# Dropout, adjacency product and layer norm: a first load of u in two pieces, a final store in two halves

**Profiler page.** How to read it: one execution, slowest core, us unless ns; L and a number is a source line. 1 busy time by engine, 2 the same in 40 slices (tenths; PEclk the granted TensorE clock), 3 DMA queues, 4 the chain that set the end, 5 groups by cost and what they waited for, 6 DMA issues and landing times.

```text
span 647.8 us, 6290 instructions
## 1 busy us (share of the span) xinstructions
PE 505.6 (78%) x2906; PEld 215.9 (33%) x2906; DVE 39.8 (6%) x48; ACT 37.8 (6%) x56; POOL 0.7 (0%) x6
## 2 busy tenths in 40 slices
PE   0286988786879788876978788797689787997796
PEld 0032333333334333332433333233234233322255
DVE  4910000000000000000000000000000000000000
ACT  0000010001001000100000010001001000100001
POOL 0000000000000000000000000000000000000000
PEclk9997989889889889989899989798989798999999
DMA  9999999999999999999999999999999999999995
GB/s 356 437 435 434 435 420 419 437 435 443 438 431 429 419 434 437 440 437 428 425 428 440 437 437 431 425 425 440 441 434 437 416 431 427 426 430 424 432 420 226
DMA packets 11962, 274.90 MB, mean 424 GB/s; under 512 B 1584, under 2 KB 2992, under 8 KB 4784
## 3 DMA queue, kind: packets, MB, share of 16 engines
q1 hardware_dynamic: 10224, 272.63, 97.9%
q10 hardware_dynamic: 1728, 2.10, 0.9%
HBM read 272.63 MB, written 2.10 MB: 424 GB/s over the span
## 4 chain that ended last, share of the span: by engine, by line
DMA 72%; PE 27%; SPq 1%; issue 0%; ACT 0%; DVE 0%
DMA adj_ring<-adj_tiles 61%; PE acc L177 25%; DMA adj_ring<-adj_wide 5%; DMA adj_ring<-adj_single 5%; PE acc L199 1%; SPq L128 0%; SPq L129 0%; PE z L185 0%; PE z L191 0%; PE z L207 0%; SPq L136 0%; SPq L131 0%; ACT sq L282 0%; ACT std L285 0%; DVE y L318 0%
## 5 line engine op out<-in xcount | busy, mean ns | idle before, releaser
L177 PE MATMUL acc<-adj_ring,xd 128*64 128x384 f32 (+1 forms) x2560 | 473.1, 530 | 135.8 <-DMA adj_ring<-adj_tiles 126.8
L177 PEld LDWEIGHTS acc<-adj_ring,xd 128*64 128x64 f32 x2560 | 189.8, 146 | 413.0 <-issue 249.7
L306 DVE TENSOR_REDUCE sq_sum<-sq 128x6 f32<-128x384 f32 (+1 forms) x10 | 5.7, 566 | 574.0 <-ACT sq L268 574.0
L266 ACT COPY aggT<-acc 128x384 f32<-128x384 f32 (+1 forms) x10 | 4.9, 490 | 420.0 <-PE acc L177 420.0
L266 ACT ACT_TABLE_LOAD x9 | 11.5, 1283 | 161.1 <-DMA out<-y 160.0
L199 PE MATMUL acc<-adj_ring,xd 128*64 128x128 f32 x248 | 15.0, 276 | 1.9 <-DMA adj_ring<-adj_single 1.9
L199 PEld LDWEIGHTS acc<-adj_ring,xd 128*64 128x64 f32 x248 | 13.3, 137 | 4.0 <-DMA adj_ring<-adj_single 3.6
L271 ACT ACT_TABLE_LOAD x9 | 11.5, 1283 | 0.2
L185 PE MATMUL z<-xc,ident 128*128 (+1 forms) x20 | 9.3, 549 | 1.2 <-DMA adj_ring<-adj_wide 1.2
L191 PEld LDWEIGHTS z<-ident,aggT 128*128 128x128 f32 x62 | 7.7, 191 | 3.3 <-ACT aggT L266 3.2
L191 PE MATMUL z<-ident,aggT 128*128 128x128 f32 x62 | 8.7, 277 | 0.0
(11 more groups left out here) (20 smaller groups left out, 8.9 us busy)
## 6 DMA issues: line engine op xcount, KB each, us to landing
adj_ring<-adj_tiles SPq DMA_DIRECT2D x36, 6144.0 KB, 32.3
adj_ring<-adj_wide SPq DMA_DIRECT2D x16, 2048.0 KB, 31.8
adj_ring<-adj_single SPq DMA_DIRECT2D x2, 1536.0 KB, 38.5
xd<-u SPq DMA_DIRECT2D x4, 512.0 KB, 7.2
xc<-x SPq DMA_DIRECT2D x4, 512.0 KB, 7.9
out<-y ACTq DMA_DIRECT2D x9, 192.0 KB, 18.5
adj_ring<-adj_single SPq DMA_DIRECT2D x1, 1152.0 KB, 34.8
adj_ring<-adj_single SPq DMA_DIRECT2D x1, 1024.0 KB, 36.8
```

Of the source, the lines that this page charges most:

```text
L177: last = nc.tensor.matmul(acc[h * D:(h + 1) * D, 0:width], xd[:, first + b, :], adj_ring[:, col:col + width], start=(first + b == 0), stop ...
L266: nc.scalar.copy(aggT[:, 0:width], acc[:, 0:width]).then_inc(acc_copied, 1)
L306: nc.vector.tensor_reduce(sq_sum[:, 0:cb], sq[:, 0:cb], AX.X, ALU.add).then_inc(sq_summed, 1)
```

**Old kernel.**

| | before |
|---|---|
| median of 3 runs | 649.68 us (649.59 to 649.77) |
| profiled execution, its own time | 649.56 us |
| span of its profile | 647.8 us |
| PE busy | 505.6 us (78%) |
| ACT, DVE busy | 37.8 us, 39.8 us (6% each) |
| bytes moved, mean rate | 274.90 MB, 424 GB/s |
| chain that ended last | DMA 72%, PE 27%, SPq 1% |

**Reference program.**

```python
keep = (u >= P_DROP).astype(x.dtype)
x_drop = x * keep / (1.0 - P_DROP)
x = _layernorm(x + jnp.matmul(adj, x_drop), axis=-1)   # (v - mean) / sqrt(var + 1e-5)
```

**Patch.** The load of the first part of u is issued as two transfers, of partitions 0 to 15 and of 16 to 127, each with a semaphore; VectorE waits for both and for x. The store of the last row is issued by ScalarE for partitions 0 to 63 and by SyncE for 64 to 127, and each waits for its own half.

```diff
@@ -39,6 +39,7 @@
 LOADS = [MAIN + WIDE_TILES, MAIN + WIDE_TILES + len(SINGLE_LOADS[0])]
 XPARTS = 4
 XB = ROWS // XPARTS
+FIRST = 16
 P_DROP = 0.1
 EPS = 1e-5
 
@@ -91,6 +92,7 @@
         z1 = [bank(f"z1_{i}") for i in range(2)]
 
         x_loaded = [sem(f"x_loaded{i}") for i in range(XPARTS)]
+        first_loaded = sem("first_loaded")
         adj_loaded = [sem(f"adj_loaded{i}") for i in range(SLOTS)]
         last_loaded = [sem(f"last_loaded{i}") for i in range(PLACES)]
         tile_used = sem("tile_used")
@@ -118,6 +120,7 @@
         y1_ready = sem("y1_ready")
         out_stored = sem("out_stored")
         last_stored = sem("last_stored")
+        half_stored = sem("half_stored")
 
         block = ctx.enter_context(nc.Block())
 
@@ -125,7 +128,12 @@
         def _(sp):
             for i in range(XPARTS):
                 part = slice(i * XB * D, (i + 1) * XB * D)
-                sp.dma_start(xd_flat[:, part], u_rows[:, part]).then_inc(x_loaded[i], 16)
+                if i == 0:
+
+                    sp.dma_start(xd_flat[0:FIRST, part], u_rows[0:FIRST, part]).then_inc(first_loaded, 16)
+                    sp.dma_start(xd_flat[FIRST:P, part], u_rows[FIRST:P, part]).then_inc(x_loaded[i], 16)
+                else:
+                    sp.dma_start(xd_flat[:, part], u_rows[:, part]).then_inc(x_loaded[i], 16)
                 sp.dma_start(xc_flat[:, part], x_rows[:, part]).then_inc(x_loaded[i], 16)
             for s in range(SLOTS):
                 sp.dma_start(adj_ring[:, s * SLOT:(s + 1) * SLOT], adj_tiles[s]).then_inc(adj_loaded[s], 16)
@@ -161,6 +169,10 @@
                                  ).then_inc(last_loaded[n % PLACES], 16)
                     first += P * size
                     n += 1
+
+            sp.wait_ge(y1_ready, 2)
+            sp.dma_start(out_rows[D:P, SINGLE_ROW[1] * D:ROWS * D], y1[1][D:P, :]).then_inc(half_stored, 16)
+            sp.wait_ge(half_stored, 16)
 
         @block.gpsimd
         def _(pool):
@@ -285,7 +297,9 @@
             nc.scalar.activation(std1[i][:, :], sq_sum1[i][:, :], ACT.Sqrt,
                                  scale=1.0 / D, bias=eps[:, :]).then_inc(std1_ready, 1)
             act.wait_ge(y1_ready, i + 1)
-            act.dma_start(out_rows[:, SINGLE_ROW[i] * D:(SINGLE_ROW[i] + 1) * D], y1[i][:, :]).then_inc(last_stored, 16)
+            rows = P if i == 0 else D
+            act.dma_start(out_rows[0:rows, SINGLE_ROW[i] * D:(SINGLE_ROW[i] + 1) * D],
+                          y1[i][0:rows, :]).then_inc(last_stored, 16)
 
         @block.scalar
         def _(act):
@@ -324,6 +338,8 @@
             nc.vector.tensor_tensor(fold[:, :], ident[:, 0:D], ident[:, D:P], ALU.add).then_inc(fold_ready, 1)
             for i in range(XPARTS):
                 part = slice(i * XB * D, (i + 1) * XB * D)
+                if i == 0:
+                    dve.wait_ge(first_loaded, 16)
                 dve.wait_ge(x_loaded[i], 32)
                 nc.vector.tensor_scalar(xd_flat[:, part], xd_flat[:, part], P_DROP, 1.0 / (1.0 - P_DROP),
                                         ALU.is_ge, ALU.mult).then_inc(mask_ready, 1)
```

**Outcome.** New time over old: 1.0017, so close to no change.

The kernel after the change took 650.51 us (median of 21 runs, 650.13 to 650.90), the kernel before 649.37 us in the runs beside it (649.19 to 649.77). The ratio is 1.0017, 95% interval 1.0011 to 1.0024: 1.14 us slower. The profiled execution of after took 650.38 us with a span of 648.6 us. It is 0.13 us under its median, as the profiled execution of before (649.56 us) is 0.19 us above its own, so the two traces show 0.8 us of the 1.14.

A forecast was written before the change was run, and what follows sets the result against it. The prediction took loads to bound the kernel, with the change touching only the stream's two ends. It summed 649.68 - 0.15 (start) - 0.1 (end) to about 649.4 us, range 648.8 to 650.0.

The forecast's parts named there:

- within 0.2%: Whole kernel: a time within 0.2% of the kernel before, chance 0.88; faster by more 0.07, slower by more 0.05.
- Both terms of the sum: Start and end of the load stream: minus 0.15 us at the start and minus 0.1 us at the end.
- The bound: Middle stretch: loads bound the kernel, with a DMA share of 1.05 and 452 GB/s.
- must go through unchanged: From start to end: the stream runs at its own rate, so a shift at the start reaches the end unchanged.
- The start: First load of u: if issue time goes by partitions, up to 0.34 us earlier; half the gain taken, minus 0.15 us.
- The other side: First load of u: if an issue is a fixed cost, its bulk is issued 0.44 us later, some 0.2 us lost.
- The end: Last row's store: two halves on two queues shorten the issue, and the 32 KB a little; minus 0.1 us.
- can shorten the issue by at most 0.17 us: Last row's store: two halves on two queues save at most 0.17 us of ScalarE's 0.34 us issue.
- The prediction's slower side: Both ends: fixed issue cost loses 0.2 us, two stores with two waits end 0.3 us later, for 650.2 us.
- VectorE's longer wait: Start: waiting for both pieces of u costs nothing, since VectorE waits for both and x anyway.

**Why the prediction was wrong.**

The kernel became 1.14 us slower (649.37 to 650.51 us), where 0.28 us faster was forecast. It stayed within 0.2%, which had the largest chance, but beyond the range, and the direction was wrong. Both terms of the sum had the wrong sign. The main cause is the store in two halves: alone it cost 0.64 us. The first load in two pieces cost 0.47 us alone.

**The bound was right.** The loads bound the kernel, and in the kernel after a shift at the start does go through: the bytes loaded lag by 0.48 us at 1 MB and still by 0.35 us at 272 MB, and y of the last row begins 0.25 us later. That it must go through unchanged, as the prediction had it, is too strong: a load has landed with the last of the sixteen increments of its semaphore, that of one late load sets the end, and with the 112 partitions loaded first it came 0.27 us earlier though the bytes lagged by 0.7 us.

**The start, forecast at minus 0.15 us, measured plus 0.47.** The prediction weighed an issue whose time goes by partitions against one of fixed cost, and took half of the gain of the first. No row bore the first out, and the trace after refutes it: 16 partitions took 0.41 us to issue, 128 had taken 0.39. The first packet moved at 1.83 us against 1.78 us, so nothing at all started earlier. The other side, which the prediction named, was the right mechanism with too small a price, 0.2 us; by its own numbers, 0.44 us less the 0.14 us that 64 KB take at 452 GB/s, it was 0.3. It reckoned with the bulk of u, and left out that the first load of x, issued at 1.67 us instead of 1.19, also waits. With the 16 partitions issued by ScalarE, x was issued at 1.20 us and the 0.47 us were gone, while the packets of u and x took each DMA engine nearly as long (11.55 us, against 11.66). So SyncE's extra issue is the likely cause; that run also spread the pieces over two queues. The prediction also left out that the pieces themselves move slowly. With the fourth load split instead, in a stream under way, the engines were fully busy at 266 GB/s instead of 424, and the kernel lost 0.97 us. At the head the pieces cost nothing once x was not issued later; the DMA share there was 0.78 from 2 to 4 us in the kernel before, so idle time may have hidden them, which no run shows by itself.

**The end, forecast at minus 0.1 us, measured plus 0.64.** The step that failed is "can shorten the issue by at most 0.17 us", half of the 0.34 us of the whole store. The issue of a half took 0.53 us, and not the first time only: where ScalarE issued three halves, the first two took 1.17 us together and the third 0.48. With one half stored, and the other left out, the kernel took 0.33 us more than with the whole store. The half's first packet came 1.18 us after its issue began, that of the whole store after 0.84. The prediction had no such term, and neither had the first theory after it, that two issues at one moment slow each other.

**The second store.** The prediction's slower side had two stores with two waits end 0.3 us later. With two whole stores issued at one moment the kernel took 0.24 us more: right in kind and size. Together 0.33 + 0.24 = 0.57 of the 0.64 us.

**VectorE's longer wait** was said to cost nothing, and no run speaks against it: in the kernel with ScalarE's 16 partitions VectorE waits for both pieces as well, and it lost nothing.

Why a half takes longer to issue, and why pieces of 16 and 112 partitions move more slowly, is not settled. Nor is why the last increment of that late load was less late with the 112 partitions first.

**What to carry to other kernels.**

An issue has a price of its own, 0.34 to 0.60 us for the transfers that were cut here, which did not fall with the bytes; so before a transfer is cut, look at what is issued behind it, and whether the piece is still handled as the whole was. Both cuts of this change made pieces that were slower than the whole, so look first at transfers over all 128 partitions where their time counts. A second transfer at the very end is not free even if it is as quick to issue as the first: a whole store beside the last one added 0.24 us. And to tell whether a delay of a stream reaches the end, read when the last increment of the late loads came, not only how many bytes had moved.

**What the runs showed of the hardware that was not expected.**

A store of 64 partitions with 256 bytes each took 0.48 to 0.60 us to issue, one of 128 partitions 0.34 to 0.38; with no other store beside it, its first packet came 1.18 us after the issue began, against 0.84.

Two stores issued within 0.01 us by SyncE and ScalarE did not run side by side as halves: SyncE's packets ended 1.39 us after ScalarE's issue had begun, and ScalarE's packets began at 1.44. Whole stores did overlap (0.84 to 1.13 and 0.96 to 1.25 us).

A load cut into 16 and 112 partitions in the middle of a full stream lowered the rate to 266 GB/s for 2 us with a DMA share of 1.05, against 424 GB/s at 1.03. A busy share of 1 there does not mean the full rate: the rate beside it has to be read too.

The sixteenth increment of the semaphore of the third load from the end came 1.2 to 1.5 us after the fifteenth in nine of the ten kernels, and 0.29 us after it in the one that loads 112 partitions first; y of the last row moved with it to 0.01 us in all but one kernel, that with two whole stores, where it was 0.05 us off.
